# Gathering by edge chunk, with a ring slot looked up for every step

## The edit

The gathers of a pass are issued once for each chunk: 784 (98 groups of 8) and not 832. A chunk's ring slot is its number modulo 32. For each step a table row now holds three more integers, made on VectorE beside the tile number: the ring slot of its chunk, the number of gather groups that must have landed, and, by chunk, the number of half groups of sums after which the chunk's slot is free. TensorE reads eight slots and one count into registers for each group of steps and addresses the ring by them; ScalarE reads a count before it stages indices. SyncE waits for each landed gather group and counts it on one semaphore. The sort lays the edges out on 128 partitions by 784 columns, with pads in the last row, scatters 784 columns of 128, and stages 28 of them at a time and not 16. Two of the first four sets of row gathers, and one field of the sorted records, are loaded by ordinary DMAs. In the SAGE passes `keep` now holds the transposed features, so VectorE copies them into TensorE's operand, and the transposition on TensorE and two ScalarE copies of each tile are gone.

```diff
+CHUNK_GROUPS = -(-CHUNKS // GROUP)
 OUT_TILES = 7
-HIST_ROWS = 125
-HIST_COLS = E // HIST_ROWS
+HIST_COLS = 784
+HIST_ROWS = P
+LAST_HIST = E - (HIST_ROWS - 1) * HIST_COLS
 NO_NODE = 1 << 20
-SORT_SLOTS = 32
+SORT_SLOTS = 56
...
-        tile_row = [sb("tile_row", [1, TAB], I32), early[0:1, 3 * TAB:4 * TAB].bitcast(I32)]
+        rows = [sb("rows", [P, TAB], I32), early[:, 3 * TAB:4 * TAB].bitcast(I32)]
+        tile_row, slot_row, need_row, free_row = ([a[32 * q:32 * q + 1, :] for a in rows] for q in range(4))
...
+        of_step = room.take(4 * STEP_TILES)
+        step_tile, step_slot, step_need, chunk_free = (of_step[:, q * STEP_TILES:(q + 1) * STEP_TILES] for q in range(4))
...
+        groups_of = [-(-(CHUNK_GROUPS - k) // LAP) for k in range(LAP)]
...
-                self.v = Steps(sem(name + "_vector"), [("self", -4)], 0)
-                self.s = Steps(sem(name + "_scalar"), [("fetch", 0), ("hT", -2)], 0)
-                self.t = Steps(sem(name + "_tensor"), [("hT", 0), ("prod", -3)], 0)
+                self.v = Steps(sem(name + "_vector"), [("fetch", 0), ("self", -1)], 0)
+                self.t = Steps(sem(name + "_tensor"), [("prod", 0)], 0)
...
+            def relay(l):
+
+                def groups(i, ks):
+                    for k in ks:
+                        sp.wait_ge(gathered[k], 16 * GROUP * (l * groups_of[k] + i + 1))
+                        sp.sem_inc(arrived, 1)
+                whole = CHUNK_GROUPS // LAP
+                with sp.Fori(0, whole) as i:
+                    groups(i, range(LAP))
+                groups(whole, range(CHUNK_GROUPS % LAP))
...
-                sp.dma_start(tile_row[k][0:1, :], tileD[k].rearrange("(o a) b -> o (a b)", o=1)).then_inc(tile_in, 16)
+                for q, row in enumerate((tile_row, slot_row, need_row, free_row)):
+                    sp.dma_start(row[k], tileD[k][STEP_TILES * q:STEP_TILES * (q + 1), :].rearrange(
+                        "(o a) b -> o (a b)", o=1)).then_inc(tile_in, 16)
                 if k == 0:
+                    for q, a in ((0, srcD), (2, typD)):
+                        sp.dma_start(raw_i[:, q], a.rearrange("(i p) e -> p i e", p=P)).then_inc(chunk_rows, 16)
                     stage_in()
...
-            act.dma_start(hist_src, src.rearrange("(p c) -> p c", p=HIST_ROWS)).then_inc(hist_in, 16)
-            act.dma_start(hist_dst, dst.rearrange("(p c) -> p c", p=HIST_ROWS)).then_inc(hist_in, 16)
-            act.dma_start(hist_w, w0.rearrange("(p c) -> p c", p=HIST_ROWS)).then_inc(hist_in, 16)
+            act.wait_ge(psem("hist_pads"), 1)
+            full = (HIST_ROWS - 1) * HIST_COLS
+            for to, a in ((hist_src, src), (hist_dst, dst), (hist_w, w0)):
+                act.dma_start(to[0:HIST_ROWS - 1, :], a[0:full].rearrange("(p c) -> p c", c=HIST_COLS)).then_inc(hist_in, 16)
+                act.dma_start(to[HIST_ROWS - 1:HIST_ROWS, 0:LAST_HIST], a[full:E].rearrange("(o c) -> o c", o=1)
+                              ).then_inc(hist_in, 16)
...
+            def keep_turned(S):
+                def do(t, i, b):
+                    act.wait_ge(S.t.sem, S.t.at("hT", t))
+                    nc.scalar.copy(keep[:, ds(t, 1), :].rearrange("p o (k e) -> p (o k) e", k=2), TT[b]
+                                   ).then_inc(S.s.sem, 1)
                 return do
 
             def stage_indices(table, l):
-
-                def pair(it, i, c):
-                    for k in range(2 * c, 2 * c + 2):
-                        act.wait_ge(half_sums, 2 * (l * GROUPS + LAP * i + k + 1))
+                done = free_row[1 if l in (0, 1, 5) else 0]
+
+                def groups(i, ks):
+                    for k in ks:
+                        if isinstance(i, int) and i < 1:
+                            act.wait_ge(half_sums, 2 * (LAP + l * GROUPS))
+                        else:
+                            sums_done = act.value_load(done[:, ds(GROUP * LAP * (i - 1) + GROUP * (k + 1) - 1, 1)],
+                                                       min_val=1, max_val=2 * GROUPS)
+                            act.wait_ge(half_sums, 2 * (LAP + l * GROUPS) + sums_done)
                         nc.scalar.copy(stage[:, GROUP * k:GROUP * (k + 1)],
                                        table[:, ds(GROUP * LAP * i + GROUP * k, GROUP)]).then_inc(staged, 1)
-                if l not in own_products:
-                    walk_pairs(act, pair)
-                    return
-                Q = own_products[l]
-
-                def fetch(t, i, b):
-                    if not first(t):
-                        act.wait_ge(Q.t.sem, Q.t.at("hT", t - 2))
-                    nc.scalar.copy(wide(nh[b]), keep[:, ds(t, 1), :]).then_inc(Q.s.sem, 1)
-                walk_pairs(act, pair, Q.s, dict(fetch=fetch, hT=high(Q)), pair_first=True)
+                groups(0, range(LAP))
+                with act.Fori(1, CHUNK_GROUPS // LAP) as i:
+                    groups(i, range(LAP))
+                groups(CHUNK_GROUPS // LAP, range(CHUNK_GROUPS % LAP))
...
-                for to, table in ((raw_i[:, 0, i, :], srcD), (raw_i[:, 1, i, :], dstD), (raw_i[:, 2, i, :], typD),
-                                  (raw_f[:, 3, i, :], w1D)):
+                for to, table in ((raw_i[:, 1, i, :], dstD), (raw_f[:, 3, i, :], w1D)):
...
-                    nc.gpsimd.tensor_copy(stage[0:HIST_ROWS, n * h:n * (h + 1)], rank_i[:, ds(at, n)]
+                    nc.gpsimd.tensor_copy(sort_stage[:, n * h:n * (h + 1)], rank_i[:, ds(at, n)]
...
-                            out=by_srcD, out_offset=bass.IndirectOffsetOnAxis(ap=stage[0:HIST_ROWS, j:j + 1], axis=0),
+                            out=by_srcD, out_offset=bass.IndirectOffsetOnAxis(ap=sort_stage[:, j:j + 1], axis=0),
                             in_=rec_stage[:, j, :], in_offset=None).then_inc(sorted_out[h], 16)
...
-                with pool.Fori(0, LAPS) as i:
-                    for k in range(LAP):
-                        pool.wait_ge(staged, l * GROUPS + LAP * i + k + 1)
+                def lap(i, ks):
+                    for k in ks:
+                        pool.wait_ge(staged, l * CHUNK_GROUPS + LAP * i + k + 1)
                         pool.sem_inc(passed, 1)
                         for j in range(GROUP):
                             slot = GROUP * k + j
@@ -743,6 +789,9 @@
                                 out=ring[:, slot, :], out_offset=None, in_=table,
                                 in_offset=bass.IndirectOffsetOnAxis(ap=stage[:, slot:slot + 1], axis=0)
                             ).then_inc(gathered[k], 16)
+                with pool.Fori(0, CHUNK_GROUPS // LAP) as i:
+                    lap(i, range(LAP))
+                lap(CHUNK_GROUPS // LAP, range(CHUNK_GROUPS % LAP))
...
+                step(nc.vector.tensor_scalar(step_int, step_chunk, LAP * GROUP - 1, None, ALU.bitwise_and))
+                step(nc.vector.tensor_copy(step_slot, step_int))
+                step(nc.vector.tensor_scalar(step_int, step_chunk, 3, None, ALU.logical_shift_right))
+                step(nc.vector.tensor_scalar(step_need, step_int, 1.0, float(CHUNK_GROUPS), ALU.add, ALU.min))
+                for i in range(STEP_TILES):
+                    step(nc.vector.tensor_scalar(cmp[:, i, :], thr, last_f[:, i:i + 1], None, ALU.is_le))
+                step(nc.vector.tensor_reduce(last_tile, cmp, AX.X, ALU.add))
+                step(nc.vector.tensor_tensor(step_int, snum, last_tile, ALU.add))
+                step(nc.vector.tensor_scalar(step_int, step_int, 2, None, ALU.logical_shift_right))
+                step(nc.vector.tensor_scalar(chunk_free, step_int, 1.0, float(2 * GROUPS), ALU.add, ALU.min))
+                dve.sem_inc(psem("of_step"), 1)
...
+            def fetch(Q):
+                def do(t, i, b):
+                    if not first(t):
+                        dve.wait_ge(Q.t.sem, Q.t.at("prod", t - 2))
+                    nc.vector.tensor_copy(nhT[b][:, :, :].rearrange("p k e -> p (k e)"),
+                                          keep[:, ds(t, 1), :].rearrange("p o e -> p (o e)")).then_inc(Q.v.sem, 1)
...
-                    walk_pairs(dve, pair, Q.v, dict(self=own(Q, l - 2)))
+                    walk_pairs(dve, pair, Q.v, dict(fetch=fetch(Q), self=own(Q, l - 2)))
...
-                pe.wait_ge(psem("step_chunk"), k + 1)
-                nc.tensor.transpose(ps_h[0:STEP_TILES, P:2 * P], step_tile, ident[:, :]).then_inc(prep_pe, 1)
+                pe.wait_ge(psem("of_step"), k + 1)
+                nc.tensor.transpose(ps_h[0:4 * STEP_TILES, P:2 * P], of_step, ident[:, :]).then_inc(prep_pe, 1)
...
+            slots_r = [pe.alloc_register(f"step_slot{j}") for j in range(GROUP)]
+            pe.wait_ge(tile_in, 16 * 8)
+
             def sums(l):
+                n = 1 if l in (0, 1, 5) else 0
+
                 def pair(it, i, c, between=None):
                     for k in range(2 * c, 2 * c + 2):
                         if between and k % 2:
                             between()
```

(106 more changed lines are left out.)

21 lines of the change are left out of this document (10 added, 11 removed).

## What the kernel has to compute

```python
# layer 0: two hops; 1: three SAGE layers; 2: one convolution (sums by src); 3: 16 relations
support = h @ weight
h1 = segment_sum(w0[:, None] * support[dst], src); h2 = segment_sum(w0[:, None] * h1[dst], src)
x = x + relu(hop_w[0] * h1 + hop_w[1] * h2 + h)
for l in range(3):
    agg = segment_sum(h[src], dst) * inv_deg
    h = h @ W_self[l] + agg @ W_neigh[l] + bias[l]      # relu, but for the last
x = x + h
x = x + leaky(segment_sum(w[:, None] * h[dst], src) @ W + b)       # w from the degrees
x = x + relu(segment_sum(all_msg[rel_type, src] * w1 * gate, dst))
```

## Baseline

| | |
|---|---|
| median of 3 runs | 10035.34 us (10034.92 to 10039.58) |
| profiled execution | 10030.4 us, span 10028.6 us |
| busy, share of the span | PE 55%, PEld 40%, DVE 49%, ACT 9%, POOL 66% |
| granted TensorE clock, mean | 0.753 |
| indirect DMAs issued by GpSimd | 5824 in the passes, 800 in the sort |
| HBM traffic | 95 GB/s over the span |

### Profiler output for the unedited kernel

The page is one execution under the profiler, slowest core; times in us unless marked ns, Lnnn a source line. Parts: engine busy times, 40 slices in busy tenths (PEclk is TensorE's granted clock), DMA queues, the critical chain, the costliest instruction groups (busy, mean ns, idle before and its releaser), DMA issues. The chain is left out here.

```text
span 10028.6 us, 97056 instructions
## 1 busy us (share of the span) xinstructions
PE 5551.0 (55%) x18844; PEld 4048.3 (40%) x18844; DVE 4893.0 (49%) x11221; ACT 946.4 (9%) x2840; POOL 6642.0 (66%) x7017
## 2 busy tenths in 40 slices
PE   5350005555455555555655565555355579985555
PEld 4230004444344434444544444444244444444443
DVE  7940006555555554444444444444644433345555
ACT  0020000000000030000200020000100014430000
POOL 3877777777677747777577767777577740027776
PEclk8555557777777787888878788878677789987777
DMA  1020013333333343333333333333333333433333
GB/s 26 2 51 4 2 12 105 105 105 105 117 105 105 105 131 105 105 105 105 100 105 105 105 100 105 105 105 100 112 105 105 105 119 135 136 126 105 105 105 116
DMA packets 503447, 953.36 MB, mean 95 GB/s; under 512 B 139260, under 2 KB 315779, under 8 KB 503308
## 3 DMA queue, kind: packets, MB, share of 16 engines
q0 software_dynamic: 306496, 769.08, 27.7%
q1 hardware_dynamic: 185302, 175.43, 5.3%
q10 hardware_dynamic: 11574, 8.03, 0.3%
HBM read 795.44 MB, written 157.34 MB: 95 GB/s over the span
## 5 line engine op out<-in xcount | busy, mean ns | idle before, releaser
L1276 PE MATMUL ps_sum<-ring,onehot 128*128 128x256 f32 x11648 | 4069.5, 525 | 3259.2 <-DMA ring<-table,stage 2647.6
L742 POOL DMA_INDIRECT ring<-table,stage x4992 | 4718.0, 945 | 1596.7 <-issue 1526.5
L1276 PEld LDWEIGHTS ps_sum<-ring,onehot 128*128 128x128 f32 x11648 | 3117.9, 274 | 4209.7 <-issue 3046.0
L1035 DVE TENSOR_TENSOR acc<-acc,ps_sum 128x256 f32 x4992 | 2099.2, 421 | 3103.1 <-PE ps_sum L1276 2502.6
L716 POOL DMA_INDIRECT by_srcD<-ring,stage x800 | 967.1, 1209 | 274.1 <-issue 228.4
L742 POOL DMA_INDIRECT ring<-rel_table,stage x832 | 786.5, 945 | 294.8 <-issue 294.8
L754 POOL COPY acc<-zeros 128x256 f32 (+1 forms) x245 | 103.1, 421 | 1013.4 <-ACT nh L638 706.1
L1231 PE MATMUL ps_sum<-ring,nhT 128*128 128x512 f32 x1568 | 710.6, 596 | 0.6
L1035 DVE TENSOR_TENSOR keep<-keep,ps_sum 128x256 f32 x832 | 349.9, 421 | 427.7 <-PE ps_sum L1276 329.4
L1021 DVE TENSOR_SCALAR onehot<-ps_M,early 128x128 f32<-128x128 f32 x1664 | 548.9, 402 | 17.7 <-issue 17.6
L1231 PE MATMUL ps_M<-W,nhT 128*128 128x256 f32 x1372 | 417.8, 432 | 96.5 <-DVE nt L986 86.8
(11 more groups left out here) (155 smaller groups left out, 2825.0 us busy)
## 6 DMA issues: line engine op xcount, KB each, us to landing
rel_table<-onehot SPq DMA_DIRECT2D x392, 256.0 KB, 2.1
ring<-table,stage POOLq DMA_INDIRECT x4992, 2.7
table<-nt SPq DMA_DIRECT2D x245, 128.0 KB, 1.7
ring<-rel_table,stage POOLq DMA_INDIRECT x832, 2.7
by_srcD<-ring,stage POOLq DMA_INDIRECT x800, 2.6
nx<-in_x_dram SPq DMA_DIRECT2D x96, 128.0 KB, 2.1
table<-acc SPq DMA_DIRECT2D x1, 6272.0 KB, 19.9
x1D<-ny SPq DMA_DIRECT2D x49, 128.0 KB, 1.9
```

The costliest lines, as they stand in the source:

```text
L742: nc.gpsimd.indirect_dma_start(out=ring[:, slot, :], out_offset=None, in_=table, in_offset=bass.IndirectOffsetOnAxis(ap=stage[:, slot:slot ...
L1035: nc.vector.tensor_tensor(a, a, ps_sum[:, j:j + 1, :], ALU.add).then_inc(added, 1)
L1276: ins = nc.tensor.matmul(ps_sum[:, j, :], onehot[:, GROUP * (k % 2) + j, :], ring[:, GROUP * k + j, :], start=True, stop=True)
```

## Forecast, written ahead of the run

GpSimd was taken to bound the seven passes, and the sort too. 10035 us less 420 for gathers, 25 for fewer and 183 for cheaper scatters, plus 30 of allowances, gave 9437, say 9440 us; range 9390 to 9640 us.

## On the chip

Run time went down by 5.5%.

The changed kernel takes 9480.67 us (median of 4 runs, 9478.6 to 9482.07) against 10035.13 us: a ratio of 0.9447, 95% interval 0.943 to 0.9463, or 554 us less. The prediction was 9440 us with a range of 9390 to 9640 us.

The account below looks back on a forecast made before the run.

Parts of the forecast that it names:

- The main cause: In the seven passes: 48 gathers fewer in each, 336 in all at 1.25 us on GpSimd, about 420 us less.
- the room: In the passes: TensorE fits its register reads into about 3.2 us beside 6.2 us of matmuls per group of steps.
- The rival: In the passes: register reads and SyncE's relay hold TensorE 5 us a group, ending about 10,780 us; chance of slower 0.04.
- The two allowances: Time added: 10 us for longer preparation of the step table, 20 us for a later last group in each pass.
- the term that was mis-sized: In the sort on GpSimd: 25 us saved by sixteen fewer scatters and 183 us by cheaper ones.
- the number of rows: In the sort: the odd 125 rows make a scatter dearer, so 784 scatters give back 183 us; held a little likelier.
- the scatter itself: In the sort: scatters are dearer by nature, so their price saves nothing or loses a few us; total about 9620 us.

## Review

### Why the prediction was right in direction and size, and which terms were off

**The main cause, as forecast: 336 gathers fewer on the engine that sets the pace.** GpSimd issues a gather every 1.25 us in every pass, before and after. Before there were 832 in a pass, now 784, and a pass went from 1038.5 to between 979.0 and 980.4 us from its first gather to its last. Seven passes give 413 us of the 554 us measured; the forecast had 420 us. With the old kernel's machinery kept whole and 52 of 832 gathers left out of a pass, the pass took 973.6 us, again 1.25 us for each one left out, though TensorE and VectorE did all their steps. With gathers of 64 rows and not 128 in a pass they still came one every 1.20 us, so it is the issuing on GpSimd that sets the pace and not the bytes. With the sort's old layout put back into the changed kernel it took 9598.94 us, still 437 us faster than the kernel before.

**TensorE had the room.** The forecast gave it 3.2 us in a group for reading eight slots and a count into registers. The trace of the changed kernel shows 5.4 us of matmuls and 4.5 us of idle time between two groups, ended by SyncE's count of landed gathers; the reads are done in that time, and GpSimd's pace is unbroken. How long the reads alone take is not shown. The rival, in which register reads and the relay through SyncE held TensorE 5 us in each group and the time went to 10,780 us, did not come.

**The two allowances.** The forecast allowed 20 us for the last groups of the passes and 10 us for the longer preparation of the step table. The passes gain their 59 us each, and from the last gather of pass 0 to the first of pass 1 it is 32.6 us where it was 33.2. From the last scatter of the sort to the first gather of pass 0 it is 33.3 us where it was 33.1. Neither cost is seen.

**The sort was the term that was mis-sized.** The forecast took 25 us for 16 fewer scatters and 183 us for cheaper ones, 208 us in all, since a scatter of 125 rows took 1178 ns and a gather of 128 rows 946. It left open whether the number of rows or the scatter itself made that difference, and held the first only a little likelier. It is the number of rows: gathers cut to 125 rows cost 1200 ns, and with the sort put back on 125 partitions the scatter was at 1178 ns again. That the number is odd, as the forecast put it, does not say enough: 125 and 127 rows, both odd, cost 1200 and 2538 ns. The order of the prices is that of the rows for each DMA engine when they are split evenly. Three things made the gain ahead of pass 0 136 us:

- The price fell for three scatters in four. The first 180 or so take 1307 ns with 125 rows and with 128, because the degree histogram runs on VectorE and TensorE beside them; held back until the sort was over, it left every scatter at 958 ns. The others fell to 958 ns and not to the gather's 945. So the mean fell by 168 ns and not 233, which is 132 us. The trace of the kernel before already had the sign of it, a mean of 1209 ns over a median of 1178.
- The sort starts 33 us later, which the forecast did not see; its 10 us were for the step table. The edges now fill 127 full rows and a part, and a load of 127 rows went through one DMA engine at 25 GB/s. Cut into 112 and 15 rows, the ranking started 42 us earlier and the kernel took 9436.71 us.
- Against these, batches of 28 and not 16 saved 23 us of waits for the staged records (22.4 us against 45.7) and 10 us of the copies that stage them, which the forecast had not counted. Idle time put down to issue grew by 13 us.

The measured terms in the sort are 19 us of busy time for 16 fewer scatters, 132 for the lower mean, 10 for the copies and 10 for less idle time, which is 171 us where first to last scatter shows 169.5; less the 33 us of the later start that is some 137 us, and the first gather of pass 0 starts 136 us earlier. With 413 us in the passes this makes 549 us, and the profiled spans differ by 10028.6 - 9477.9 = 550.7 us. That the forecast of 9440 us came within 41 us is in part luck: the sort's gain was set 38 us too high and the late start's 33 us were missing, against 30 us of allowances that were not needed.

On the price of the histogram, the Trainium skill, "SBUF — State Buffer", section "Who interferes with whom", says that an instruction of VectorE with both inputs in SBUF contends with GpSimd's reads. The histogram's one-hots are such an instruction. The trace agrees so far as scatters beside it take 1307 ns against 958 without it, while in the passes, where VectorE's additions have one input in PSUM, gathers stay at 946 ns. The same section of the Trainium skill infers that an instruction of this kind does not hold up the descriptors of a DMA issued by GpSimd, as they need the write interface; if VectorE is the cause, the 1307 ns do not bear that out. A busy TensorE is not enough by itself: in the input stage behind the histogram it is busier (51 us in 100 against 32) and a scatter takes 958 ns. No run took VectorE's part away alone, so the cause within the histogram stays open.

### What to carry to other kernels

Where one engine issues at a fixed pace and the others wait, count its issues: each one taken away is worth its whole interval, and work added elsewhere costs nothing while it fits in the wait. Choose the number of rows of a DMA by how it divides over the engines, for plain loads as for indirect ones: 128 and 112 are cheap, a gather of 125 costs a quarter more, and one of 127 is 2.7 times as dear, with plain loads of 127 at 25 GB/s; so a layout with pads can beat an exact one and can also hide a bad split in its last load. When a mean stands above its median, find out where the dear ones lie before pricing a change of all of them.

### What the runs showed of the hardware that was not expected

- GpSimd's time for an indirect DMA hardly depends on the number of rows: 64 rows took 899 ns and 128 rows 946. It depends on how they divide: 120 rows 979 ns, 125 rows 1200 ns, 127 rows 2538 ns. With 127 rows a gather came only every 3.8 us (784 of them in 2988 us): beside the 2538 ns there were 1.27 us of idle time put down to issue before each, and not 0.30 us; what they are is not shown.
- A plain load of 127 rows of 3136 bytes moved at 25 GB/s with one engine in 16 busy, and the DMAs queued behind it showed the wait as their own issue time, 10 to 16 us.
- A scatter takes 1307 ns beside the histogram whether it has 125 or 128 rows: the two prices, the split and the neighbour, do not add up there.
